# A convolution, attention and mixture-of-experts kernel on eight cores: output transposes in four parts, shorter filler runs, and the last attention group handed on by halves and tiles

### What does this kernel compute?

```python
x = _L0_conv_ref(x, ...)              # elu, two 3x3 convolutions, causal attention, residual
t = _to_tokens(x)                     # [4, 4096, 128]
t = t + _L1_attn_ref(_ln_t(t))        # z (z^T z): the Gram product of the normalised tokens
t = t + _L1_ffn_ref(_ln_t(t), ...)    # experts

def _L1_attn_ref(x):
    scores = jnp.einsum('btd,bsd->bts', x, x)
    return jnp.einsum('bts,bsd->btd', scores, x)

def _L1_ffn_ref(x, gate_w, gate_b, weight1, weight2):   # E = 64 experts, K = 8, H = 512
    logits = jnp.einsum('bsd,ed->bse', x, gate_w) + gate_b
    probs = jax.nn.softmax(logits, axis=1)               # over the tokens
    vals, idx = jax.lax.top_k(probs.transpose(0, 2, 1), K)
    ...                                                  # pool the chosen tokens, by expert
    h = jax.nn.gelu(jnp.einsum('ebd,edh->ebh', h, weight1), approximate=False)
    out = jnp.einsum('ebh,eho->ebo', h, weight2)
    ...
    outputs = outputs.at[...].add(weighted)              # back to the chosen tokens
    return outputs
```

### What does the change do?

- The last group's attention values are copied from PSUM in two halves, and each half of `mix` waits for its own half.
- For the last group each of the four Gram products waits for its own tile of `zr`, not for all four.
- `lin` no longer waits at its start for the copy of the last `zt`. Its four banks are taken in another order (`lin_bank`), so that only the fourth `lin` waits for that copy.
- The 32 products that turn T for the output are cut into four parts (`turn_out`): one stands before and one behind the last turns of the normalised tokens, two stay behind the last logits.
- `stay_warm` runs 17 instead of 24 products (`WARM_Z`) in the last `mix` and 12 instead of 15 (`WARM`) before the turns of `p`.
- The maximum over both halves of the tokens and its negative stand behind the comparison on VectorE, on a semaphore of their own (`s_most`).
- In the seventh of the second normalisations (n = 6) the tile of GpSimd goes to VectorE.
- The loads of the second expert weights wait for the last part of the turned output.

Left out of the diff: new semaphores, renumbered waits, and `ps[:, n, :]` replaced by `lin_bank(n)` at the final products and copies.

```diff
@@ -63,8 +63,8 @@
-WARM_START, WARM_Z, WARM_LIN, WARM, WARM_OUT = 6, 24, 7, 15, 5
-DVE_TILES = (0, 0, 0, 0, 0, 0, 1, 2)
+WARM_START, WARM_Z, WARM_LIN, WARM, WARM_OUT = 6, 17, 7, 12, 5
+DVE_TILES = (0, 0, 0, 0, 0, 0, 2, 2)
 HT = TOK // 2
 PAIRS = GROUPS // 2
@@ -610,9 +612,14 @@
             return slice(at, at + E)
+        def lin_bank(n):
+
+
+            return ps[:, (bank_of[("zt", GROUPS - 1)] + 1 + n) % LS, :]
+
         def pool_tiles(n):
-            return POOL_TILES[n % 2]
+            return POOL_TILES[n % 2] if n < GROUPS - 2 else 0
         def forms_of_x(eng, g):
@@ -723,7 +730,7 @@
             load_w2(0)
-            sp.wait_ge(t1_ps, 1)
+            sp.wait_ge(t1_ps, 4)
             load_w2(1)
             load_w2(2)
@@ -924,6 +931,8 @@
                 pe.wait_ge(a_out.sem, a_out.at(g))
                 for h in range(2):
+                    if h and g == GROUPS - 1:
+                        pe.wait_ge(s_asb, 1)
                     bank = ring_bank((f"mh{h}", g))
                     for r in range(2):
@@ -943,9 +952,14 @@
             def gram(g):
-                pe.wait_ge(z_out.sem, z_out.at(g))
+                if g < GROUPS - 1:
+                    pe.wait_ge(z_out.sem, z_out.at(g))
                 bank = ring_bank(("gram", g))
                 for r in range(NT):
+                    if g == GROUPS - 1 and r < NT - 1:
+                        pe.wait_ge(s_tile, r + 1)
+                    elif g == GROUPS - 1:
+                        pe.wait_ge(z_out.sem, z_out.at(g))
                     mm = pe.matmul(bank[:, 0:C], zr[:, r, :], zr[:, r, :], start=(r == 0), stop=(r == NT - 1))
                 mm.then_inc(mmm.sem, 1)
@@ -974,17 +988,20 @@
             pe.wait_ge(gram_out.sem, gram_out.at(GROUPS - 1))
-            pe.wait_ge(zt_out.sem, zt_out.at(GROUPS - 1))
+            pe.wait_ge(zt_out.sem, zt_out.at(GROUPS - 2))
             pe.wait_ge(t_out.sem, t_out.at(GROUPS - 1))
             def lin(n):
+
+                if n == LS - 1:
+                    pe.wait_ge(zt_out.sem, zt_out.at(GROUPS - 1))
                 if n >= LS:
...
                 for r in range(NT):
                     tile = NT * ORDER[n] + r
-                    mm = pe.matmul(ps[:, n % LS, 128 * r:128 * r + 128], zt[:, 128 * tile:128 * tile + 128], G[:, :],
+                    mm = pe.matmul(lin_bank(n)[:, 128 * r:128 * r + 128], zt[:, 128 * tile:128 * tile + 128], G[:, :],
                                    start=True, stop=True)
                 mm.then_inc(lin_ps.sem, 1)
@@ -1017,25 +1034,34 @@
                               stop=True).then_inc(logit_ps.sem, 1)
+            def turn_out(n):
+
+
+                pe.wait_ge(t1_out.sem, t1_out.at(max(n + LS, 2 * n + 1)))
+                for t in range(4 * n, 4 * n + 4):
+                    for h in range(2):
+                        rows = out_rows(n, h)
+                        mm = pe.matmul(lin_bank(n)[rows, 128 * (t % 4):128 * (t % 4) + 128],
+                                       T[:, TOK // 256 * h + t, 0:CH], ident,
+                                       start=(t % 4 == 0), stop=False, skip_group_check=True)
+                mm.then_inc(t1_ps, 1)
+
             for n in range(LS):
                 lin(n)
             stay_warm(WARM_LIN)
             for n in range(GROUPS):
+                if n == GROUPS - 2:
+                    turn_out(0)
                 turn_z2(n)
+                if n == GROUPS - 1:
+                    turn_out(1)
                 if n + LS < GROUPS:
                     lin(n + LS)
...
                     logits(n // 2 - 1)
             logits(PAIRS - 1)
-
-
-            for t in range(TOK // 256):
-                n = t // 4
-                for h in range(2):
-                    rows = out_rows(n, h)
-                    mm = pe.matmul(ps[rows, n, 128 * (t % 4):128 * (t % 4) + 128], T[:, TOK // 256 * h + t, 0:CH], ident,
-                                   start=(t % 4 == 0), stop=False, skip_group_check=True)
-            mm.then_inc(t1_ps, 1)
+            turn_out(2)
+            turn_out(3)
@@ -1119,7 +1145,7 @@
                 for h in range(2):
                     rows = slice(E * h, E * h + E)
-                    mm = pe.matmul(ps[out_rows(n, h), n, :], oo[rows, :], p[rows, GT * n:GT * n + GT], start=False,
+                    mm = pe.matmul(lin_bank(n)[out_rows(n, h), :], oo[rows, :], p[rows, GT * n:GT * n + GT], start=False,
                                    stop=True, skip_group_check=True)
                     mm.then_inc(fin, 1)
@@ -1261,7 +1287,12 @@
                 if g:
                     act.wait_ge(mmm.sem, mmm.at(k))
-                act.activation(asb[:, :], pvbank, ACT.Identity, bias=con[:, K_TINY:K_TINY + 1]).then_inc(a_out.sem, 1)
+                if g < GROUPS - 1:
+                    act.activation(asb[:, :], pvbank, ACT.Identity, bias=con[:, K_TINY:K_TINY + 1]).then_inc(a_out.sem, 1)
+                    return
+                for h, done in ((0, a_out.sem), (1, s_asb)):
+                    cut = slice(GT // 2 * h, GT // 2 * (h + 1))
+                    act.activation(asb[:, cut], pvbank[:, cut], ACT.Identity, bias=con[:, K_TINY:K_TINY + 1]).then_inc(done, 1)
             def z(g):
@@ -1332,7 +1363,7 @@
-            act.wait_ge(tkd, 4)
+            act.wait_ge(s_most, 2)
             act.activation(probs[:, 0:HT], p[:, 0:HT], ACT.Exp, bias=tk[:, 2, 1:2],
                            accum_out=sums[:, 0:1]).then_inc(tke, 1)
@@ -1595,6 +1626,8 @@
                     ins = dve.tensor_scalar(out_tiles[r], T[:, NT * g + r, :], mv[:, g % 2, r, 0:1],
                                             rs[:, g % 2, 1, r:r + 1], ALU.subtract, ALU.mult)
+                    if r < NT - 1:
+                        ins.then_inc(s_tile, 1)
                 ins.then_inc(out_sig.sem, 1)
@@ -1643,7 +1676,7 @@
                 here = slice(NT * ORDER[n], NT * ORDER[n] + NT)
                 dve.wait_ge(lin_ps.sem, lin_ps.at(n))
-                dve.tensor_tensor(T[:, here, :].rearrange("p t c -> p (t c)"), ps[:, n % LS, :],
+                dve.tensor_tensor(T[:, here, :].rearrange("p t c -> p (t c)"), lin_bank(n),
                                   T[:, here, :].rearrange("p t c -> p (t c)"), ALU.add).then_inc(t1_out.sem, 1)
@@ -1734,32 +1767,31 @@
             dve.tensor_copy(other[E:2 * E, :], own[0:E, :]).then_inc(tkd, 1)
             dve.wait_ge(tkd, 2)
-            dve.tensor_tensor(most[:, 0:1], own[:, 0:1], other[:, 0:1], ALU.max).then_inc(tkd, 1)
-            dve.wait_ge(tkd, 3)
-            dve.tensor_scalar(most[:, 1:2], most[:, 0:1], -1.0, None, ALU.mult).then_inc(tkd, 1)
-
             for h, before in enumerate((ALU.is_gt, ALU.is_ge)):
                 rows = slice(E * h, E * h + E)
...
                                         own[rows, :].unsqueeze(2).broadcast_to([E, 8, 8]), before)
             ins.then_inc(tkd, 1)
-            dve.wait_ge(tkd, 5)
+            dve.tensor_tensor(most[:, 0:1], own[:, 0:1], other[:, 0:1], ALU.max).then_inc(s_most, 1)
+            dve.wait_ge(tkd, 3)
             dve.tensor_reduce(rank, cmp[:, :, :], AX.X, ALU.add).then_inc(tkd, 1)
-            dve.wait_ge(tkd, 6)
+            dve.wait_ge(s_most, 1)
+            dve.tensor_scalar(most[:, 1:2], most[:, 0:1], -1.0, None, ALU.mult).then_inc(s_most, 1)
+            dve.wait_ge(tkd, 4)
             dve.wait_ge(s_fb, 64)
             dve.tensor_tensor(place, rank, xc[:, X_RANK:X_RANK + 8], ALU.add).then_inc(tkd, 1)
-            dve.wait_ge(tkd, 7)
+            dve.wait_ge(tkd, 5)
             dve.scalar_tensor_tensor(out=kept, in0=place, scalar=8.5, in1=own, op0=ALU.is_lt, op1=ALU.mult)
             dve.tensor_scalar(none, place, 8.5, BIG, ALU.is_gt, ALU.mult).then_inc(tkd, 1)
-            dve.wait_ge(tkd, 8)
+            dve.wait_ge(tkd, 6)
             dve.tensor_tensor(taken, kept, none, ALU.add).then_inc(tkd, 1)
-            dve.wait_ge(tkd, 9)
+            dve.wait_ge(tkd, 7)
             dve.wait_ge(s_big, 1)
             dve.sem_inc(s_held, 1)
             dve.match_replace(left[:, :], taken, p[:, :], GONE).then_inc(tkd, 1)
-            dve.wait_ge(tkd, 10)
+            dve.wait_ge(tkd, 8)
             dve.wait_ge(tke, 1)
             for k in range(PAIRS):
```

More of the change, by code:

```diff
@@ L484, in program @@
         s_w3 = semaphore("w3_summed")
+        s_asb = semaphore("second_half_copied")
+        s_tile = semaphore("last_group_tiles")
         s_held = semaphore("held")
@@ L588, in program @@
         logit_ps, logit_out, top_out = (signal(n) for n in ("logit_products", "logits_out", "pair_top8"))
-        tkd, tke, tot, p_out, s_big, t1_ps = (semaphore(n) for n in (
-            "topk_steps", "topk_exp", "denominators", "p_out", "big_columns", "t1_products"))
+        tkd, s_most, tke, tot, p_out, s_big, t1_ps = (semaphore(n) for n in (
+            "topk_steps", "topk_most", "topk_exp", "denominators", "p_out", "big_columns", "t1_products"))
         pt_out = [semaphore("p_copied_act"), semaphore("p_copied_dve")]
@@ L1353, in _ @@
```

(8 more changed lines are left out.)

### What does the profiler show before the change?

One profiled execution on the slowest core, in us unless ns is written; L12 is line 12 of the kernel. 1 busy time (PEld: TensorE's weight loads), 2 busy tenths in 40 slices (PEclk: granted clock), 3 DMA queues, 4 the chain that ended last, 5 costly groups with the idle time before them and its releaser, 6 DMA issues. The chain is left out here.

```text
span 360.7 us, 6404 instructions; the slowest of 8 cores (357.4 to 360.7 us)
## 1 busy us (share of the span) xinstructions
PE 331.5 (92%) x2386; PEld 243.4 (67%) x2386; DVE 249.5 (69%) x586; ACT 184.2 (51%) x324; POOL 100.4 (28%) x121
## 2 busy tenths in 40 slices
PE   0999999999999999999999999999999878798994
PEld 0498989899978987968856655654544875584232
DVE  2999969978787778579688789889221478681033
ACT  2568645535255445364555665665798049531001
POOL 6000054759692542412203011102010147200000
PEclk9999999999999999999999999999999999999998
DMA  6820110100001001000010049539500299459903
GB/s 122 250 73 3 38 37 18 75 2 0 3 0 32 2 1 28 2 11 22 0 31 0 2 130 268 216 112 287 214 3 0 72 294 315 174 233 267 316 4 116
DMA packets 8030, 34.02 MB, mean 94 GB/s; under 512 B 1344, under 2 KB 1984, under 8 KB 4800
## 3 DMA queue, kind: packets, MB, share of 16 engines
q1 hardware_dynamic: 8000, 33.62, 29.9%
HBM read 32.57 MB, written 1.05 MB: 93 GB/s over the span
## 5 line engine op out<-in xcount | busy, mean ns | idle before, releaser
L1530 DVE TENSOR_REDUCE mpart<-ps 128x1 f32<-128x512 f32 (+2 forms) x144 | 87.1, 639 | 21.1 <-PE ps L863 18.7
L1254 ACT ACTIVATE ex<-ps 128x512 f32<-128x512 f32 (+1 forms) x136 | 74.1, 586 | 53.6 <-PE ps L885 42.8
L783 PE MATMUL ps<-cp,w2s 128*128 128x256 f32 (+1 forms) x576 | 89.5, 292 | 0.7 <-DVE cp L1498 0.6
L783 PEld LDWEIGHTS ps<-cp,w2s 128*128 128x128 f32 x576 | 78.7, 189 | 12.2 <-issue 7.8
L863 PE MATMUL ps<-kst,qst 128*128 128x512 f32 (+2 forms) x144 | 55.3, 404 | 0.4 <-DVE qm L1553 0.2
L885 PE MATMUL ps<-qm,kst 128*128 128x512 f32 (+2 forms) x144 | 52.0, 394 | 0.8 <-DVE qm L1553 0.3
L915 PE MATMUL ps<-ex,vs 128*17 128x512 f32 (+2 forms) x288 | 38.2, 562 | 0.2 <-ACT ex L1254 0.2
L863 PEld LDWEIGHTS ps<-kst,qst 128*128 128x128 f32 x144 | 26.5, 189 | 14.2 <-ACT ex L1254 5.3
L783 PE MATMUL ps<-xp,w1s 128*128 128x256 f32 (+1 forms) x252 | 34.7, 288 | 0.0
L885 PEld LDWEIGHTS ps<-qm,kst 128*128 128x128 f32 x144 | 25.9, 189 | 12.6 <-ACT ex L1254 6.9
L783 PEld LDWEIGHTS ps<-xp,w1s 128*128 128x128 f32 x252 | 32.1, 189 | 1.4 <-issue 1.0
(11 more groups left out here) (214 smaller groups left out, 531.8 us busy)
## 6 DMA issues: line engine op xcount, KB each, us to landing
wa<-in_f SPq DMA_DIRECT2D x11, 1024.0 KB, 13.9
late<-in_f SPq DMA_DIRECT2D x6, 1024.0 KB, 15.2
xn<-in_x_nat SPq DMA_DIRECT2D x8, 256.0 KB, 3.3
zt<-in_f SPq DMA_DIRECT2D x2, 1024.0 KB, 7.6
T<-in_f SPq DMA_DIRECT2D x2, 1024.0 KB, 7.2
z<-in_f SPq DMA_DIRECT2D x2, 1024.0 KB, 12.5
xi<-in_x_cm SPq DMA_DIRECT2D x6, 320.0 KB, 3.2
T<-in_w SPq DMA_DIRECT2D x1, 1152.0 KB, 11.5
```

The costliest lines, as they stand in the source:

```text
L783: mm = pe.matmul(acc[:, a, dst, :], w[:, wi, dy, form, lo:lo + C], x[:, xi_, src, form, :], start=(m == wi == xi_ == 0), stop=(m >= HALF - ...
L1254: act.activation(ex[:, n % ESL, 0:w], ring(("exp", g, u))[:, 0:w], ACT.Exp).then_inc(e_out.sem, 1)
L1530: dve.tensor_reduce(mpart[:, g % 2, r, c:c + 1], ring(st)[:, 0:w], AX.X, ALU.max).then_inc(smax.sem, 1)
```

### How fast was the old version?

| stretch or step (us from the span's start) | what the profile shows |
|---|---|
| whole span | PE busy 92%, DVE 69%, ACT 51%, POOL 28% |
| 278.96 to 288.66 | last group from the copy of its values to the first product with G |
| 295 to 312 | PE busy 11.81 of 17.00 us, DVE 13.26, ACT 13.76, granted clock 1.00 |
| 307.72 to 308.88, 311.16 to 312.04 | PE idle between the last turns of the normalised tokens |
| 312.04 to 313.1 | the last logit products |
| 315.44 and 315.64 | VectorE starts the two steps of the maximum, 0.16 and 0.15 us long |
| 320.94 | first turn of `p` on PE |
| 328.94 to 342.95 | first expert product, PE busy all through |
| 330.07, landed 13.9 us later | the last 1024 KB of expert weights |
| 344.34 to 351.48 | second expert product |

### Did it help?

The kernel now needs 0.81% less time.

The changed kernel takes 360.97 us, median of 13 runs, against 363.65 us before: ratio 0.9919, 95% interval 0.9903 to 0.9935, so 2.95 us less (2.4 to 3.5). In a later comparison against the kernel before it came out at 0.9923 (0.9893 to 0.9954). Ratios and intervals here use only those executions in which no die of four cores runs long at a lower clock, while the medians beside them are over all executions, so that a ratio is not the quotient of the two medians.

The account below looks back on a forecast made before the run. Chains of waits through single steps, not any engine's total, were taken to bound the two changed stretches. 1.85 + 0.7 + 0.15 = 2.7 us off gave 361.2 us, 0.7% less, between 359.6 and 363.3.

Parts of the forecast that it names:

- The three terms at the end of attention: Last group's handover between engines: value copy, Gram products and products with G, one behind the other, 1.85 us off together.
- Copy in halves: End of attention: the value copy takes 0.69 us before the first mix product; half in front takes off 0.25 us.
- Gram by tiles: End of attention: three of four Gram products run beside VectorE's 1.12 us of tile writes, so 0.85 us goes.
- First product with G no longer behind the copy of the last transposed tiles: End of attention: G is ready earlier, so about 0.75 us of TensorE's 0.79 us idle before these products goes.
- The tile moved from GpSimd to VectorE: Between 295 and 312 us, where ScalarE and VectorE set the pace: nothing that can be counted.
- In the tail: Behind the last logits: TensorE is free near 318.8 us, VectorE's p becomes the limit, 0.7 of some 2.5 us counts.
- The maximum behind the comparison: VectorE's chain in the tail: moving the maximum takes perhaps 0.15 us off.
- The way to a slower kernel that I named: Before the turns of p: TensorE idles 1.3 us, clock halves over 5.8 us of turning and pooling, ending about 367 us.

### Why was the prediction right, and which terms were off?

**The main cause.** The forecast was a sum of single waits on one chain of small steps, 2.7 us in all, and 361.2 us; measured were 360.97 us, by the ratio 2.95 us less than before (2.4 to 3.5). The cause is that chain. From the copy of the last attention values to the last copy of the output, a core with the full clock took 77.95 us before and 75.60 after. With the end-of-attention part alone it took 76.24, with the tail part alone 77.30: 1.71 and 0.65 us, which add up to the 2.35 us of the whole. About three quarters of the gain stand at the end of attention. That the forecast total lies so near the measured time is partly luck: its terms were together 0.35 us larger than what the chain gave, and the measured gain was larger than the chain by about as much or more.

**The three terms at the end of attention** were put at 1.85 us and measured 1.73.
- Copy in halves: forecast 0.25, measured 0.21 us (the mix starts 0.58 instead of 0.79 us behind the start of the copy). A half takes 0.47 us, where the whole took 0.69, so a half is well over half the price; the two together take 0.84 us. By the Trainium skill, page "ScalarE: Activation LUTs", section "What ACT_TABLE_LOAD costs", such a copy with a bias column has a fixed part of about 280 ns beside 0.833 ns per element, and neighbours overlap by 93 ns. As estimates that makes 0.71 us for 512 and 0.89 us for two times 256; the traces have 0.69 and 0.84.
- Gram by tiles: forecast 0.85, measured 0.67 us. This term was mis-sized. Three of the four products were to run beside VectorE, which puts the first one 0.32 us behind the start of VectorE's first tile, where it had been 1.17; it started 0.50 us behind it. Each of the four tiles takes VectorE 0.34 to 0.35 us (they overlap, so that four take 1.11), and 0.15 us more passed before the product that waited for the first one, for which I had allowed 0.05 to 0.1.

```profile
L1627 DVE TENSOR_SCALAR zr<-T,mv,rs x4: 339/340/346, 285.9 to 286.7; 128x128 f32<-128x128 f32 x4
```

- First product with G no longer behind the copy of the last transposed tiles: forecast 0.75, measured 0.85 us. With this wait put back alone, the product came 8.82 us behind the copy of the values instead of 7.97, again 0.10 us after that copy's end.

**Nothing was lost in the stage that follows.** From the first product with G to the last logits it took 23.38 us before and 23.41 after. The tile moved from GpSimd to VectorE gave nothing that can be seen there, as forecast.

**In the tail** I forecast that some 2.5 us of freed TensorE time would count for only 0.7, since VectorE's p becomes the limit, and 0.85 us with the maximum moved; on a core with the full clock the tail gave 0.65. The limit changed over as forecast: the first turn of p came 0.72 us earlier (9.01 to 8.29 us behind the last logits), of which VectorE's shorter chain is 0.08, and 0.07 us was given back before the first expert product. The maximum behind the comparison was put at 0.15 us and gave 0.08: the comparison starts earlier by the two small steps, but both of them now stand between the later ones. Putting all output turns back behind the last logits, with the shorter filler run kept, changed nothing on a core with the full clock (75.59 against 75.60 us). So on such a core the six filler instructions taken out are enough for the gain, and moving turns forward as well only turns TensorE's work into a wait of 1.54 us. (Moving the turns with the fillers left alone was not run; it would free 1.7 us, an estimate from 3.69 us of turns before and 1.95 us left behind the logits, and so should be enough too.) In the time it is otherwise: with the turns put back the ratio was 0.9972, against 0.992 with them moved, since the clock fell among the last logits on four of eight profiled cores and they took 78.3 us. That the early turns prevent this is likely, as on none of 32 profiled cores with early turns did the clock fall there, but how they would do so is not shown.

**The way to a slower kernel that I named did happen, in part.** I had the clock fall behind the shortened fillers, at 367 us in all. Behind the idle 1.54 us it fell to 1.2 GHz on 2 of 8 cores, for some 3.4 us, and cost them 1.57 us (from the first turn of p to the first expert product 9.53 against 7.96 us). Both cores had started the chain at least 3 us ahead of the slowest, so the time of this execution does not show it. Others do: when the changed kernel was timed again, 9 of 88 cores had a mean clock of 0.992 or 0.993, which is what one such fall leaves, and the slowest core was one of them in 5 of 11 executions; with the tail part alone 23 of 64 cores had it, the slowest in 7 of 8, and the ratio was 0.9992. (Profiled cores with one such fall have just these mean clocks.) The sum left this fall out, and it held because the fall was rare in the whole change; why it is more frequent in the tail part alone is not shown. What I sized wrongly was how long it lasts: I had let it hold through all of turning and pooling and lose 5.8 us.

**The rest of the measured gain lies in how far the slowest core trails.** The chain explains 2.35 us, the interval of the first comparison begins at 2.36 and that of the second, 1.7 to 3.9 us, holds it. In the second one the core in the middle of each execution gained on average 2.4 us (358.34 to 355.90 us), as the chain says, and the slowest 3.0 us (360.69 to 357.68). The moment at which the last core starts the chain lay anywhere between 277.2 and 280.0 us in the eight profiled executions, more than any term of this change. It goes back to the first 30 us, which the change does not touch: there TensorE was busy 19.9 us on the two slowest cores before and 20.4 us on the slowest after, where the others had 22.2 to 23.7. Why one core or two start late, and whether the 0.6 us are more than scatter, stays open.

### What carries over to other kernels?

When a kernel's end is a chain of small steps across engines, price a change wait by wait: which of the signals ends last in front of each step, and how far behind it is the next one. Freeing an engine counts only until the next signal becomes the last; here TensorE got ready 2.2 us earlier, and 1.5 us of that became a wait. Filler products are not free to shorten: they should end where the data arrives, since idle time beyond that buys nothing and puts the clock at risk. And changes of a few tenths of a microsecond are read from the lengths of stretches on many cores, which agreed to 0.05 us here, where the ratio of times was uncertain to 0.6 us and more. Such lengths of undisturbed cores do not say how often a core is disturbed; for that, look at the clock and span of every core in all executions.

### What did the runs show of the hardware that I had not expected?

- The granted clock falls on some cores and not on others behind the same pattern of work: 2 of 8 cores in one execution of the changed kernel, none of 8 in another. With all output turns behind the logits it fell on 4 of 8 cores in a stage in which TensorE's idle stretches are, to 0.03 us, those of the kernel before (0.38, 1.17 and 0.91 us against 0.38, 1.17 and 0.88; one tile there had gone from GpSimd to VectorE), and there it fell on none of the 8 profiled cores. In the stages behind the attention it was at 1.0 or, where whole windows lay in it, at 0.50.
- Early in the program there is a third value. In the profiled execution of the changed kernel all eight cores had a granted clock of 0.81 between about 15 and 35 us, for 6 to 15 us (estimates from the windows). Idle time did not bring it about: on core 7 TensorE was busy all through before it, in it, and behind it, when the clock was back at 1.00. The windows of core 7:

```profile
15.00:18.00 3.00, 3.00 (x15) 1.87 (x14) 2.91 (x5) 0.94 (x2) 0.00 (x0) 1.00 0.71 161
20.00:25.00 5.00, 5.00 (x30) 4.23 (x29) 4.84 (x8) 2.80 (x5) 0.00 (x0) 0.81 0.12 26
25.00:30.00 5.00, 5.00 (x32) 4.32 (x31) 4.10 (x6) 2.90 (x4) 0.00 (x0) 0.81 0.12 43
35.00:60.00 25.00, 25.00 (x197) 23.81 (x196) 21.62 (x37) 15.56 (x25) 6.34 (x7) 1.00 0.09 27
```

The profiled executions of the kernel before and of the changed kernel timed again had 1.00 there on all cores. In the first comparison no core of the changed kernel had a mean clock above 0.998; when timed again, 37 of 88 had 1.000, and it took 359.75 in place of 360.97 us. How much of that is the 0.81, and whether the kernel before had it too in the first comparison, is not on record. The change does not touch this stage, and no run shows what brings the 0.81 about.

- Without the two filler runs TensorE idled 4.72 and 4.41 us, and the clock was at its lower level behind both, on all eight cores. That cost 1.15 us of the first stretch on every core, and 2.4 to 3.7 us in all; so the fillers that remain pay.
- The step of a signal to TensorE is not one number: the first product with G started 0.10 us behind the end of ScalarE's copy, the first Gram product 0.15 us behind the end of VectorE's first tile, which took 0.35 us. Before the change the Gram products started 0.05 us behind the end of the fourth tile.
